# Mixture-of-experts stage of a gated cross-attention kernel: 38 single-expert blocks per half become 24 whole blocks and 8 blocks of two 128-row units

### What is the reference?

```python
def _L0_ffn_ref(x, sW1, sb1, sW2, sb2, rW1, rb1, rW2, rb2, gW, gb):
    shared_enc = _expert_stack(x, sW1, sb1, sW2, sb2).sum(0)
    weights = softmax(x @ gW + gb, axis=-1)
    topv, topi = top_k(weights, 3)
    gated = (one_hot(topi, 15) * topv[..., None]).sum(axis=-2)
    router_out = _expert_stack(x, rW1, rb1, rW2, rb2)   # W2 . gelu(W1 . x + b1) + b2, for each expert
    return shared_enc + einsum('ebtd,bte->btd', router_out, gated) + x

x = x + tanh(g_xattn[0]) * _L0_xattn_ref(_layernorm(x), ctx_1024, ctx_1024, ...)
x = x + tanh(g_ffn[0]) * _L0_ffn_ref(_layernorm(x), ...)
```

### What does the change do?

- A half now has 24 blocks of 256 rows of one expert and 8 blocks of two units of 128 rows, each unit with its own expert: 32 blocks for each half, 64 in all. Every fourth block is of the second kind.
- A block of two units reads its layer-1 weights from DRAM by two transfers of 128 KB each, and does layer 1 in plain fp32, one matmul for each chunk and unit (four in all), without a high and a low part.
- The areas are padded to whole units of 128 rows (64 KB for each transfer of zeros, instead of 128 KB).
- The block table has more entries and is made at blocks 15 to 18 (before: 22 to 28); the routing of the last groups moves to earlier blocks too.
- The exponentials of the router for the last two groups go from POOL (a power of e) to ACT, later on; POOL scatters four times in three blocks instead of once in one.
- The first half's 48 gathers are issued one behind the other, with no wait for a block in between. All result stores go through SP.

```diff
-    NB = BT * K // BLK + E - 1
+    NX = NY = 4
+    NF = BT * K // BLK
+    NT = E + 1
+    NB = NF + NT // 2
     NU = 2 * NB
...
 def load_rows(u):
...
+                if not paired(u):
+                    sp.dma_start(x_rows[u % NX], xd[half][bass.ds(codes[u] * BLK, BLK), :].rearrange("(p c) d -> p c d", c=BC)).then_inc(rows_in[u % NX], 16)
+                    return
...
+                for i in range(2):
+                    sp.dma_start(x_rows[PAIRED][:, i, :], xd[half][bass.ds(codes[u][i] * P, P), :]).then_inc(rows_in[PAIRED], 16)
+                if u >= NX:
+                    sp.wait_ge(l1_done, (u - NX + 1) * CR)
+                for i in range(2):
+                    of = half * SLOTS + NF + v // NX * 2 + i
+                    e = sp.value_load(block_expert[0:1, of:of + 1], min_val=0, max_val=E - 1)
+                    sp.dma_start(pair_w1[:, i], w1_chunks[:, bass.ds(e * CR + CS, CR), :]).then_inc(pair_w1_in, 16)
...
-            for u, (r, m) in enumerate(later):
-                pool.wait_ge(xs_hi_ready, u + 1)
-                scatter(r, m, m + 1)
-                if u == 0:
-                    pow_logits(NG - 2, 0, GB // 2)
+            while given < len(later):
+                pool.wait_ge(xs_lo_ready, u + 1)
+                for r, m in later[given:given + (2 if u % 3 == 2 else 1)]:
+                    scatter(r, m, m + 1)
+                    given += 1
                 if u == 1:
                     pow2(NG - 1)
-                    pow_logits(NG - 2, GB // 2, GB)
-                if u == 13:
-                    pow_logits(NG - 1, 0, GB // 2)
-                if u == 14:
-                    pow_logits(NG - 1, GB // 2, GB)
-            given = 0
-            for u in range(NB + 2, NU):
-                pool.wait_ge(xs_hi_ready, u + 1)
-                for n in range(given, given + (2 if u % 3 == 0 else 1)):
-                    gather(n)
-                given = n + 1
-            for n in range(given, NG * GB * K):
+                u += 1
+            for n in range(NG * GB * K):
                 gather(n)
...
 def layer1(u):
                 for c in range(CR):
...
+                    if paired(u):
+                        for i in range(2):
+                            ins = nc.tensor.matmul(ps[:, i * P:(i + 1) * P], pair_w1[:, i, c, :], xs_whole[:, i * P:(i + 1) * P], start=True, stop=True)
+                        ins.then_inc(l1_done, 1)
+                        continue
                     nc.tensor.matmul(ps, w1_now[u % NX][:, 0, c, :], xs_hi[u % 2], start=True, stop=False)
                     nc.tensor.matmul(ps, w1_now[u % NX][:, 0, c, :], xs_lo[u % 2], start=False, stop=False)
                     nc.tensor.matmul(ps, w1_now[u % NX][:, 1, c, :], xs_hi[u % 2], start=False, stop=True).then_inc(l1_done, 1)
...
-                if u in (22, 24, 26, 28):
-                    table(1, (u - 22) // 2)
+                if 15 <= u < 19:
+                    table(1, u - 15)
```

More of the change, by code:

```diff
@@ L43, in flamingo_kernel, with paired, rounds, wholes @@
     BC = BLK // P
-    NB = BT * K // BLK + E - 1
+    NX = NY = 4
+    NF = BT * K // BLK
+    NT = E + 1
+    NB = NF + NT // 2
     NU = 2 * NB
-    NW = -(-NB // 3)
-    NX = NY = 4
+    NW = NT // 2
+    SLOTS = NF + NT
+    PAIRED = NX - 1
+    assert NF == (NX - 1) * NW and NB % NX == 0
     AREA = 4096
     SPARE = (E - 1) * AREA + BT + 2 * BLK
+    LEAST = BT * K // P
+    UNITS = LEAST + NT
+    OUT_CODES = 128
+    assert UNITS + E // 2 * BC + NT <= OUT_CODES
     HALF_ROWS = (E + 1) * AREA
     VP = 64
-    ROUTE = 11
+    ROUTE = 8
+    TABLE = 6
     PIECES = -(-NCH // 4)
     TABLE_AT = HALF * GB + 9
-    xd = nc.dram_tensor("rows_by_expert", [2 * HALF_ROWS, D], F32)
+    xd = [nc.dram_tensor(f"rows_by_expert{h}", [HALF_ROWS, D], F32) for h in range(2)]
     qd = nc.dram_tensor("q_split", [2, P, 2, GT], F32)
     kd = nc.dram_tensor("k_split", [2, P, 2, GK], F32)
-    yd = [nc.dram_tensor(f"outs_by_block{h}", [NB * BLK, D], F32) for h in range(2)]
+    yd = [nc.dram_tensor(f"outs_by_unit{h}", [(OUT_CODES + 1) * P, D], F32) for h in range(2)]
+    def paired(u):
+        return u % NX == PAIRED
+    def rounds(r, n):
+        return n * (2 * 16 if r == PAIRED else 16)
+    def wholes(u):
+        return u + 1 - (u + 1) // NX
     with ExitStack() as ctx:
@@ L88, in flamingo_kernel @@
         expert_iota = con[:, at:at + E]
[L89 to L95, removed]
+        expert_base = con[:, at + E:at + 2 * E]
+        before = con[:, at + 2 * E:at + 3 * E]
+        at += 3 * E
+        floors = con[:, at:at + 2]
+        pair_vals, unit_vals, expert_vals, one_col = (con[:, at + 2 + i:at + 3 + i] for i in range(4))
+        at += 6
+        slot_iota = con[:, at:at + SLOTS]
+        unit_iota = con[:, at + SLOTS:at + SLOTS + NT]
+        spare_codes = con[0:1, at + SLOTS + NT:at + 2 * SLOTS + NT]
+        spare_outs = con[0:1, at + 2 * SLOTS + NT:at + 3 * SLOTS + NT]
         after_r = sb("after_r", [P, P], F32R)
@@ L130, in flamingo_kernel @@
         shifted, expd = (sb(n, [P, GB, E + K]) for n in ("shifted", "expd"))
-        total, inverse = (sb(n, [P, GB]) for n in ("total", "inverse"))
+        late_shifted = sb("late_shifted", [P, 2 * GB, E + K])
+        total, inverse = (sb(n, [P, 2 * GB]) for n in ("total", "inverse"))
         picked = sb("picked", [P, GB, K, E])
@@ L138, in flamingo_kernel @@
         counts = sb("counts", [EP, 2])
[L139 to L145, removed]
+        filled = sb("filled", [P, 4])
+        slot_of = sb("slot_of", [P, 4])
+        block_at = sb("block_at", [P, SLOTS + NT])
+        block_code, block_out = (sb(f"block_{n}", [1, SLOTS]) for n in ("code", "out"))
+        block_pairs = sb("block_pairs", [1, 2, NW])
+        block_words = sb("block_words", [1, 2 * 4 * NW], I32)
+        block_expert = sb("block_expert", [1, 2 * SLOTS], I32)
         pad_count = sb("pad_count", [1, EP])
@@ L156, in flamingo_kernel @@
         picks_r = w1_ring[KS:KT].rearrange("p r m c f -> p (r m c f)")[:, 0:HQ * GK]
-        w1_now = [w1_ring[:, r] for r in range(NX)]
+        w1_now = [w1_ring[:, r] for r in range(PAIRED)]
         q_flat = q_parts[:].rearrange("p m t -> p (m t)")
@@ L503, in _ @@
             sp.dma_start(b2_all, b2.partition_broadcast(P)).then_inc(b2_in, 16)
+            outs = {}
             def store_rows(u):
                 half, v = divmod(u, NB)
-                sp.wait_ge(y_ready, u + 1)
-                sp.dma_start(yd[half][v * BLK:(v + 1) * BLK, :].rearrange("(p c) d -> p c d", c=BC), y_rows[u % NY]).then_inc(rows_out[u % NY], 16)
+                at = half * 4 * NW + 2 * NW + v // NX
+                if v % NX == 0:
+                    word = sp.value_load(block_words[0:1, at:at + 1], min_val=0, max_val=(1 << 21) - 1)
+                    outs[u] = word % OUT_CODES
+                    outs[u + 1] = word // OUT_CODES % OUT_CODES
+                    outs[u + 2] = word // (OUT_CODES * OUT_CODES)
+                sp.wait_ge(y_ready, u + 1)
+                if not paired(u):
+                    sp.dma_start(yd[half][bass.ds(outs[u] * P, BLK), :].rearrange("(p c) d -> p c d", c=BC), y_rows[u % NY]).then_inc(rows_out[u % NY], 16)
+                    return
+                word = sp.value_load(block_words[0:1, at + NW:at + NW + 1], min_val=0, max_val=(1 << 14) - 1)
+                outs[u] = (word % OUT_CODES, word // OUT_CODES)
+                for i in range(2):
+                    sp.dma_start(yd[half][bass.ds(outs[u][i] * P, P), :], y_rows[PAIRED][:, i, :]).then_inc(rows_out[PAIRED], 16)
             for u in range(NX, NU):
@@ L620, in gather @@
                     for q in range(NY):
-                        pool.wait_ge(rows_out[q], 16 * len(range(q, NB * (half + 1), NY)))
+                        pool.wait_ge(rows_out[q], rounds(q, NW * (half + 1)))
                 if j < NG - 1:
@@ L797, in gelu @@
                 if v == 0:
-                    act.wait_ge(table_ready, 3 * (half + 1))
-                e = act.value_load(block_expert[0:1, half * 3 * NW + v:half * 3 * NW + v + 1], min_val=0, max_val=E - 1)
+                    act.wait_ge(table_ready, TABLE * (half + 1))
+                at = half * SLOTS + (NF + v // NX * 2 if paired(u) else v - v // NX)
+                of = [act.value_load(block_expert[0:1, at + i:at + i + 1], min_val=0, max_val=E - 1) for i in range(2 if paired(u) else 1)]
+                size = BLK // len(of)
                 if u >= 2:
@@ L803, in gelu @@
                     act.wait_ge(l1_done, u * CR + c + 1)
-                    nc.scalar.activation(hid[u % 2][:, c, :], psum[:, 2 + c, 0:BLK], ACT.Gelu,
-                                         bias=b1c[:, bass.ds(e * CR + (CS + c), 1)]).then_inc(gelu_done, 1)
+                    for i, e in enumerate(of):
+                        ins = nc.scalar.activation(hid[u % 2][:, c, i * size:(i + 1) * size], psum[:, 2 + c, i * size:(i + 1) * size], ACT.Gelu,
```

(137 more changed lines are left out.)

169 lines of the change are left out of this document (87 added, 82 removed).

### What does the profiler show before the change?

The page is one execution under the profiler, slowest core; times in us unless marked ns, Lnnn a source line. Parts: engine busy times, 40 slices in busy tenths (PEclk is TensorE's granted clock), DMA queues, the critical chain, the costliest instruction groups (busy, mean ns, idle before and its releaser), DMA issues.

```text
span 415.0 us, 12422 instructions
## 1 busy us (share of the span) xinstructions
PE 376.3 (91%) x3840; PEld 333.7 (80%) x3840; DVE 301.3 (73%) x982; ACT 273.2 (66%) x609; POOL 253.5 (61%) x250
## 2 busy tenths in 40 slices
PE   3579999999999999999899988999999999999940
PEld 1267878787878788878899987899999997999940
DVE  6266877888888879785668967678777762687863
ACT  4338889988989897878666654566666666354400
POOL 6860120176767666675988977417777774777771
PEclk9999999999999999999999999999999999999985
DMA  4559573648373648734355458656666652233222
GB/s 146 165 158 236 187 213 107 169 137 229 121 206 113 198 126 275 257 106 157 115 179 162 147 168 262 210 169 201 188 185 204 199 146 64 77 83 103 77 76 70
DMA packets 57159, 66.30 MB, mean 160 GB/s; under 512 B 9092, under 2 KB 47748, under 8 KB 57096
## 3 DMA queue, kind: packets, MB, share of 16 engines
q1 hardware_dynamic: 47640, 49.66, 40.4%
q0 software_dynamic: 6352, 13.02, 10.8%
q10 hardware_dynamic: 3104, 2.83, 2.1%
HBM read 35.82 MB, written 29.29 MB: 157 GB/s over the span
## 4 chain that ended last, share of the span: by engine, by line
PE 60%; POOL 13%; DVE 9%; issue 7%; ACT 4%; DMA 4%; ACTq 1%; SPq 1%; DVEq 0%; POOLq 0%
PE psum L1500 14%; PE psum L1359 8%; POOL k_heads L626 8%; PE psum L1376 6%; PE psum L1480 4%; PE psum L1481 4%; PE psum L1482 4%; PE psum L1339 3%; PE psum L1470 3%; DVE max_cols L918 3%; POOL q_stack L626 2%; PE psum L1306 2%; PE psum L1349 2%; POOL expd L631 1%; PE psum L1316 1%
## 5 line engine op out<-in xcount | busy, mean ns | idle before, releaser
L564 POOL DMA_INDIRECT rows_by_expert<-xn_all,row_of x96 | 96.4, 1004 | 44.6 <-ACT probs L712 22.4
L804 ACT ACTIVATE probs<-psum,b1c 128x256 f32<-128x256 f32 x152 | 63.9, 471 | 32.4 <-PE psum L1482 29.0
L1500 PE MATMUL psum<-w_all,probs 128*128 x608 | 80.1, 275 | 0.0
L1500 PEld LDWEIGHTS psum<-w_all,probs 128*128 128x128 f32 x608 | 74.1, 191 | 0.2
L626 POOL DMA_INDIRECT k_heads<-outs_by_block,back_row x60 | 58.2, 971 | 24.3 <-issue 16.2
L712 ACT ACTIVATE probs<-psum 77x512 f32<-77x512 f32 x128 | 68.9, 590 | 2.8 <-PE psum L1359 1.5
L918 DVE TENSOR_REDUCE max_cols<-psum 128x4 fp32r<-128x312 f32 x128 | 55.2, 472 | 7.3 <-PE psum L1339 6.9
L1359 PE MATMUL psum<-q_stack,k_heads 128*77 128x128 f32 x512 | 54.1, 243 | 0.5 <-ACT q_stack L704 0.2
L1359 PEld LDWEIGHTS psum<-q_stack,k_heads 128*77 128x77 f32 x512 | 43.7, 151 | 12.7 <-issue 5.5
L1480 PE MATMUL psum<-q_parts,w_ring 128*128 128x256 f32 x152 | 49.0, 322 | 3.4 <-ACT probs L804 1.4
L1060 DVE CAST w_ring<-w 128x512 fp32r x76 | 34.9, 459 | 22.7 <-issue 19.9
(11 more groups left out here) (155 smaller groups left out, 769.7 us busy)
## 6 DMA issues: line engine op xcount, KB each, us to landing
w_raw<-rows_by_expert SPq DMA_DIRECT2D x76, 128.0 KB
outs_by_block<-probs SPq DMA_DIRECT2D x62, 128.0 KB
q_stack<-q_split SPq DMA_DIRECT2D x21, 256.0 KB
q_split<-q_parts SPq DMA_DIRECT2D x7, 512.0 KB, 3.5
k_heads<-k_split SPq DMA_DIRECT2D x90, 39.0 KB
rows_by_expert<-zeros SPq DMA_DIRECT2D x27, 128.0 KB, 4.2
k_split<-w_all SPq DMA_DIRECT2D x8, 312.0 KB, 2.2
x_all<-in_x SPq DMA_DIRECT2D x8, 256.0 KB, 4.8
```

Source lines behind the costliest of these rows:

```text
L564: nc.gpsimd.indirect_dma_start(xd[:, :], bass.IndirectOffsetOnAxis(ap=row_of[:, r, m:m + 1], axis=0), xn2_all[:, r * GB + m // K, :], None ...
L804: nc.scalar.activation(hid[u % 2][:, c, :], psum[:, 2 + c, 0:BLK], ACT.Gelu, bias=b1c[:, bass.ds(e * CR + (CS + c), 1)]).then_inc(gelu_don ...
L1500: ins = nc.tensor.matmul(psum[:, 4 + u % 2 * 2, b * P:(b + 1) * P], hid[u % 2][:, c, b * P:(b + 1) * P], w2_all[:, bass.ds(expert_of[u] * ...
```

### What were the times without the change?

| | |
|---|---|
| time, median of 3 runs | 419.06 us (417.01 to 419.25) |
| profiled execution: its span, first to last instruction, the one time that the profile gives of it | 415.0 us |
| PE busy | 376.3 us (91%) |
| DVE busy | 301.3 us (73%) |
| ACT busy | 273.2 us (66%) |
| POOL busy | 253.5 us (61%) |
| mean granted TensorE clock | 0.984 |
| DMA, mean | 160 GB/s |

### What did the forecast say?

PE was taken to bound the block stage and POOL's gathers the end: 18 us from fewer blocks and some 3 from earlier routing, about 21, less some given back by POOL, made 20 us less, 399 us; 8 in 10 between 394 and 406.

### What happened to the run time?

Slower: a run takes 8.3% more time than it did.

The changed kernel takes 453.18 us (median of four, 450.13 to 454.64) against 419.07 us: a ratio of 1.0825, 95% interval 1.078 to 1.087. The profiled execution took 454.64 us, with a span of 452.9 us.

What follows compares the result with a forecast made beforehand.

Steps and rivals of the forecast that it cites:

- PE is the limit in the block stage: Block stage: PE busy throughout; 76 blocks at 1.82 us, 138 us, become 48 x 1.82 + 16 x 2.05 = 120 us, 18 us less.
- The way to slower: Block stage: weight transfers, SP stores and denser gathers keep 0.136 us per matmul, 143 us, so 424 us; slower had chance 0.03.
- The sum itself, 399 us: Whole kernel: stage ends about 21 us earlier, POOL gives some back; 20 us less, 399 us.
- Earlier routing wins back 3 of the 4.9 us: Between 240 and 270 us, PE did 43 matmuls too few, 4.9 us lost; earlier routing should recover some 3 us.
- The tail moves along unchanged: After the blocks: POOL's 48 second-half gathers, 1.26 us apart, set the end and simply follow the earlier stage end.
- the first half's gathers, now back to back, end 1 or 2 us after the last store: POOL: first-half gathers take 60.7 us against 60 us of second-half blocks, so POOL may be free 1 or 2 us late.

### Why was the prediction wrong?

The main cause is the instruction stream of SP, the engine that issues the transfers. Four blocks cost SP 12 issues and 6 reads of the block table, where it had 8 and 1.3 before; at about 0.58 us for each issue and each read that is 10.4 us, and 10.5 to 11.4 us was the period of four blocks in the trace, while PE needs 7.5. The block stage grew from 147.8 to 178.2 us although it has 12 blocks fewer. Two runs show it from both sides. With the same weight transfers and their table reads issued by ACT instead of SP, the kernel took 426.4 us instead of 453.2. And the kernel before, given one more table read and one more transfer of 512 bytes for nearly every block (72 of 76) on SP, went from 417 to 463 us, in one run.

Point by point:

- *PE is the limit in the block stage, and fewer blocks shorten it in proportion: 76 x 1.82 us become 48 x 1.82 + 16 x 2.05.* The step that failed. PE's own sum was nearly sound (see below), but it was taken for the stage's length without a sum for SP, whose issues and table reads were put at nothing. SP's slack was to be read before: it waited 47.8 us of 136, so its stream filled some two thirds of the stage, and for every four blocks the change asks 12 issues of it where there were 8, and 6 table reads where there were 1.3. After, SP waited 9.4 us of 179, and PE 34 us for rows.
- *The way to slower: weight bytes, all stores on SP and denser gathers hold the stage at the pace of a slow stretch, 424 us.* Stores on SP were named, but priced as load on the transfers, with the DMA share. That share fell over the stage, from 0.61 to 0.50, and with the weight transfers cut to an eighth of their bytes the kernel still took 448.3 us. The bytes were not it; the number of instructions was.
- *The sum itself, 399 us.* With one store for each block and the weights of the blocks of two units loaded only once, so that neither SP nor ACT is filled by issues, the kernel took 407.0 us and the stage 135.6. So fewer blocks do shorten it, by 12 us where 21 were predicted. In that kernel four blocks took 8.0 us in a stretch without padding (329 matmuls in 40 us), where 3 x 1.82 + 2.05 = 7.5 was the price; over 16 groups that makes 8 of the 9 us that are missing, and why the blocks are slower is open. With all the weight bytes, in one transfer for each such block, the kernel took 410.9 us.
- *Earlier routing wins back 3 of the 4.9 us lost where the second half's table and padding come in.* Too much: with SP relieved, 51 matmuls were missing in 40 us there, 28 of them more than in the stretch behind, so some 3.2 of the 4.9 us were still lost and under 2 won back, an estimate. The table is earlier, but ten of the padding transfers still go through SP between loads and stores, and the chain of waits shows the second half's first rows held up until they land.
- *The tail moves along unchanged; the first half's gathers, now back to back, end 1 or 2 us after the last store.* The tail held: from the last layer-2 matmul to the end it was 73.0 us against 71.9. In the changed kernel POOL was done with the first half's gathers early and waited 19.3 us for the last store of the second half, so that part of the change cost nothing there. In the kernel of 407.0 us the two met: POOL idled 0.47 us instead of the usual 0.30 before the second half's first gather. By this, a second half of the blocks that is shorter still would meet POOL's gathers as the next limit; no run tried it.

6.4 us of the difference between the two profiled spans lie before the stage; the profiled runs of the variants started it 1.3 to 3.3 us later than the one of the kernel before. What made that is open.

The Trainium skill has a price for a table read: "DMA: Bandwidth & Descriptors", section "Latency and other measured facts", gives the `tensor_load` a floor of about 600 ns. By that figure alone the 6 reads for four blocks are 3.6 us, an estimate that could have been made in advance. The trace agrees for the whole read, with 0.58 us added. The load itself is no floor of that size in it: the TENSOR_LOAD of an expert's number is shown as 0.26 to 0.28 us on SP in the changed kernel, and the rest lies in the instructions that make an address of it and in the pauses between; here the measurement decides. "Perfetto Trace Analysis" of the Trainium skill, section "DMA Optimizations", says that balancing transfers over the engines that can issue them may help if the making of descriptors is the bottleneck. Here the move of two of the twelve issues, with their two table reads, to ACT won 25 to 27 us; with SP's stores thinned out besides, ACT's stream became the limit, and the kernel took 417.3 us.

### What carries over to other kernels?

An engine that only issues transfers has a budget like any other: count its issues and its reads of addresses from tables for one period of the loop, price both from the trace, and set the sum beside the period of the compute engine, before a split into smaller units is judged by matmuls or bytes. "Waited for others" of the issuing engine is its slack; when the change spent it here, all engines showed more idle time and the DMA share fell. Moving issues to an engine that also computes helps only until the delay reaches the operations behind them: with stores at fixed places in both, the weights as two transfers on ACT gave 417.3 us, as one transfer on SP without a table read 410.9. Here fewer transfers and fewer table reads were better than another queue.

### What did the runs show of the hardware that was not expected?

- A transfer issued by SP is shown as 0.34 us, but the next began 0.56 to 0.64 us after it began; reading one word of a table into a register and working out the address added about 0.58 us more.
- The size of a transfer hardly mattered to the issuer: with 16 KB instead of 128 KB for each weight transfer the stage changed by 1.3 us of 178. 72 transfers of 512 bytes with 72 table reads cost the kernel before 45 us.
- On ACT two table reads and two issues opened a gap of 1.71 us between two operations, and PE waited some 1.5 us at each of 14 blocks for what came behind such gaps.
